# Column sums, row scaling and the first Y blocks rearranged in the setup of a graph layer with experts

**Profile.** How to read it: one execution, slowest core, us unless ns; L and a number is a source line. 1 busy time by engine, 2 the same in 40 slices (tenths; PEclk the granted TensorE clock), 3 DMA queues, 4 the chain that set the end, 5 groups by cost and what they waited for, 6 DMA issues and landing times.

```text
span 953.1 us, 15352 instructions
## 1 busy us (share of the span) xinstructions
PE 895.1 (94%) x4446; PEld 723.6 (76%) x4446; DVE 645.7 (68%) x1558; ACT 517.2 (54%) x899; POOL 311.8 (33%) x312
## 2 busy tenths in 40 slices
PE   4766799999999999999999979999999999999996
PEld 3765588888887888878888757777777777777774
DVE  3986644756877733242424388888888888888886
ACT  3665232344444321222111378888888888888885
POOL 0699235555575634374443320000000000000000
PEclk9996899999999999999999999999999999999999
DMA  9983255686584346866776765777777777777771
GB/s 285 321 255 125 100 203 206 254 279 204 188 281 163 100 164 250 274 243 250 259 265 252 283 210 185 263 263 264 264 263 263 262 265 267 268 268 269 268 268 44
DMA packets 93022, 222.98 MB, mean 234 GB/s; under 512 B 8856, under 2 KB 59568, under 8 KB 81072
## 3 DMA queue, kind: packets, MB, share of 16 engines
q1 hardware_dynamic: 86752, 211.59, 63.1%
q0 software_dynamic: 2560, 8.39, 2.2%
q10 hardware_dynamic: 3664, 2.43, 0.9%
HBM read 157.89 MB, written 64.49 MB: 233 GB/s over the span
## 4 chain that ended last, share of the span: by engine, by line
PE 81%; DVE 7%; POOL 4%; issue 4%; ACT 2%; DMA 1%; DVEq 0%; ACTq 0%; POOLq 0%
PE bank L913 11%; PE bank L915 11%; PE bank L914 11%; PE bank L1290 7%; PE bank L1277 6%; PE bank L1292 6%; PE bank L1291 6%; PE bank L1279 6%; PE bank L1278 6%; POOL col_sum L543 3%; PE bank L858 2%; PE bank L330 2%; DVE y_lo L699 2%; PE bank L1298 1%; PE bank L1287 1%
## 5 line engine op out<-in xcount | busy, mean ns | idle before, releaser
L1366 DVE TENSOR_TENSOR gated<-c_all,act_h 128x512 f32<-128x512 f32 x256 | 177.4, 693 | 50.5 <-ACT act_h L1328 47.4
L1328 ACT ACTIVATE act_h<-bank,b_sb 128x512 f32<-128x512 f32 x256 | 176.4, 690 | 63.0 <-PE bank L1279 56.2
L1371 DVE TENSOR_TENSOR g_lo<-gated,g_hi 128x512 fp32r<-128x512 f32 x256 | 175.1, 684 | 0.2
L1335 ACT ACTIVATE g_hi<-gated 128x512 fp32r<-128x512 f32 x256 | 159.2, 622 | 4.3 <-DVE gated L1366 4.3
L1262 POOL DMA_DIRECT2D out<-fin x32 | 24.3, 761 | 372.4 <-DVE fin L1379 367.3
L913 PE MATMUL bank<-y_hi,stage 128*128 128x512 f32 x256 | 111.7, 436 | 3.1 <-DVE y_lo L699 3.1
L1290 PE MATMUL bank<-g_hi,w_hi 128*128 128x512 f32 x256 | 107.4, 420 | 5.5 <-DVE g_lo L1371 5.4
L1002 POOL TENSOR_TENSOR rstd<-var_eps,neg_half 128x4 f32<-128x4 f32 x32 | 48.9, 1527 | 180.0 <-DVE var_eps L1039 179.3
L1277 PE MATMUL bank<-z_e,w_hi 128*128 128x512 f32 x256 | 103.8, 405 | 1.2 <-ACT act_h L1328 1.2
L913 PE MATMUL bank<-y,stage 128*128 128x512 f32 x256 | 104.5, 408 | 0.0
L1007 POOL TENSOR_SCALAR z<-x,mv,rstd 128x128 f32<-128x128 f32 x128 | 102.7, 817 | 3.4
(11 more groups left out here) (118 smaller groups left out, 1582.2 us busy)
## 6 DMA issues: line engine op xcount, KB each, us to landing
c_all<-c_scratch SPq DMA_DIRECT2D x64, 1024.0 KB, 8.2
s_scratch<-stage SPq DMA_DIRECT2D x14, 2048.0 KB, 8.4
stage<-s_scratch SPq DMA_DIRECT2D x14, 2048.0 KB, 8.1
z_e<-z_scratch SPq DMA_DIRECT2D x32, 512.0 KB, 7.0
z_scratch<-z_hl SPq DMA_DIRECT2D x31, 512.0 KB, 2.7
x_raw<-in_x SPq DMA_DIRECT2D x32, 256.0 KB, 7.7
x_res<-in_x SPq DMA_DIRECT2D x32, 256.0 KB, 7.2
r_e<-res_scratch SPq DMA_DIRECT2D x32, 256.0 KB, 2.7
```

The costliest lines, as they stand in the source:

```text
L1328: act.activation(v.act_h[e % R][:, :], ps_h[e % 2][:, :], ACT.Gelu, bias=v.b1_sb[:, e:e + 1]).then_inc(gelu_done, 1)
L1335: act.activation(v.g_hi[e % R][:, :], v.gated[e % R][:, :], ACT.Copy).then_inc(hi_done, 1)
L1366: dve.tensor_tensor(out=v.gated[e % R][:, :], in0=v.c_all[s][:, e, :], in1=v.act_h[e % R][:, :], op=ALU.mult).then_inc(gated_done, 1)
L1371: dve.tensor_tensor(out=v.g_lo[e % R][:, :], in0=v.gated[e % R][:, :], in1=v.g_hi[e % R][:, :].bitcast(FP32), op=ALU.subtract).then_inc(lo ...
```

**Old kernel.**

| what | value |
|---|---|
| median of three runs | 954.29 us |
| the profiled execution, time / span | 954.83 us / 953.1 us |
| TensorE (PE) busy | 895.1 us, 94% of the span |
| VectorE (DVE) busy | 645.7 us, 68% |
| ScalarE (ACT) busy | 517.2 us, 54% |
| GpSimd (POOL) busy | 311.8 us, 33% |
| mean granted TensorE clock | 0.986 of full speed |

**Task.**

```python
# x: (8, 2048, 128), adj A: (2048, 2048), W: (128, 128), all float32
xn  = (x - mean(x)) / sqrt(var(x) + 1e-5)          # layer norm over the last axis
HW  = xn @ W
An  = relu((A + A.T) * 0.5)
D   = sum(An, axis=1);  d = D ** -0.5              # 0 where D is not above 0
out = (I - d[:, None] * An * d[None, :]) @ HW      # for each of 8 batches
x   = x + relu(out)
# then: layer norm, a router over 8 experts, the best 2 of each token,
# gelu(tokens @ w1[e] + b1[e]) @ w2[e] + b2[e], added with the router's weights
```

**Change tried.** Epsilon moves into a third column of `x_mv`, and a reduction over two columns replaces the addition. GpSimd adds up columns for row blocks 14 to 8 only; for column blocks below 7, TensorE adds the later rows straight from `s_tri` with matmuls by the column of ones. GpSimd inverts jobs row by row and scales jobs 0 to 7 earlier. ScalarE scales jobs 8 to 15 as it takes them out of PSUM, with four activations instead of one. Y blocks 15 to 12 are made in the last two row steps. The operand stage of unit 1 is made between the other Y blocks instead of behind them, and TensorE turns its groups after 4, 7, 11 and 14 blocks of unit 0.

```diff
         dve.drain()
         for q in range(Q):
-            last = dve.bn_aggr(out=v.x_mv[:, q, :], in_=v.x_stats[:, q, :])
+            last = dve.bn_aggr(out=v.x_mv[:, q, 0:2], in_=v.x_stats[:, q, :])
         last.then_inc(x_mv_done, 1)
         dve.wait_ge(x_mv_done, k + 1)
-        dve.tensor_scalar(v.x_var[:, k, :], v.x_mv[:, :, 1], v.EPS, None, ALU.add).then_inc(x_var_done, 1)
+
+        dve.tensor_reduce(out=v.x_var[:, k, :], in_=v.x_mv[:, :, 1:3], axis=AX.X, op=ALU.add).then_inc(x_var_done, 1)
...
         pool.tensor_tensor(out=hw, in0=hw, in1=v.x_rstd[:, k, :, None].to_broadcast([P, Q, P]),
                            op=ALU.mult).then_inc(hw_scaled, 1)
+
+    def wait_scaled(eng, k):
+        eng.wait_ge(hw_scaled, min(k + 1, KEPT_RAW))
+        if k >= KEPT_RAW:
+            eng.wait_ge(hw_kept, k + 1)
...
         _, m = place(k)
         act.wait_ge(hw_done, k + 1)
-        act.activation(v.hw0[:, m, :], ps_p[:, :], ACT.Copy).then_inc(hw_kept, 1)
+        if k < KEPT_RAW:
+            act.activation(v.hw0[:, m, :], ps_p[:, :], ACT.Copy).then_inc(hw_kept, 1)
+        else:
+            act.wait_ge(x_rstd_done, k + 1)
+            for q in range(Q):
+                last = act.activation(v.hw0[:, m, q * P:(q + 1) * P], ps_p[:, q * P:(q + 1) * P], ACT.Identity,
+                                      scale=v.x_rstd[:, k, q:q + 1])
+            last.then_inc(hw_kept, 1)
...
     PARTS = [(8, 16), (3, 8), (0, 3)]
     STEPS = 5
+
+    EARLY_AT = ((15, 14), (13, 12))
+    EARLY = 4
+    SECOND_AT = (7, 5, 3, 0)
     JOBS = [2, 2, 2, 2, 1, 1, 1, 1, 1, 1, 1, 1, 0, 0, 0, 0]
...
         for r, j in enumerate(ROWS):
-            if 1 <= j <= MB - 2:
+            if r < 4:
+                pr.invert(pool, jobs(r))
+            for k in jobs(r - 1):
+                if k < 8:
+                    pr.scale_kept(pool, k)
+            if 4 <= r < 12:
+                pr.invert(pool, jobs(r))
+            if 8 <= j <= MB - 2:
                 add_columns(j)
-            if r in (2, 4, 8, 12):
-                first = 4 * (2, 4, 8, 12).index(r)
-                pr.invert(pool, range(first, first + 4))
-            if r == 9:
+            if r == 10:
                 root(0)
-            if r in (10, 11, 12, 13):
-                for k in range(2 * (r - 10), 2 * (r - 10) + 2):
-                    pr.scale_kept(pool, k)
             if r == 14:
                 root(1)
         root(2)
-        for k in range(8, MB):
-            pr.scale_kept(pool, k)
...
         def y_high(m):
             act.wait_ge(d_ready, part_of(m) + 1)
-            act.wait_ge(pr.hw_scaled, MB - m)
+            pr.wait_scaled(act, MB - 1 - m)
             if m < 8:
...
                 for g in range(2, 4):
                     st.high_group(act, 0, g)
-        for m in range(MB - 1, -1, -1):
+            if r >= 14:
+                for m in EARLY_AT[r - 14]:
+                    y_high(m)
+        for m in range(MB - 1 - EARLY, -1, -1):
             y_high(m)
+            if m == 10:
+                st.high_direct(act, 1)
+            if m in SECOND_AT:
+                st.high_group(act, 1, SECOND_AT.index(m))
...
                 last = pe.matmul(out, s_tri[:, block(MB - 1, k), :], v.one_col[:, :], start=True, stop=(k == MB - 2))
             if k <= MB - 3:
-                pe.wait_ge(col_added, 14 - k)
+                pe.wait_ge(col_added, 14 - max(k, 7))
             if k != MB - 2:
-                last = pe.matmul(out, v.col_sum[:, k, :], v.one_col[:, :], start=(k == MB - 1), stop=True)
+                last = pe.matmul(out, v.col_sum[:, k, :], v.one_col[:, :], start=(k == MB - 1), stop=(k >= 7))
+            for j in range(7, k, -1):
+                if j == k + 1:
+                    pe.wait_ge(relued, until_row(j))
+                last = pe.matmul(out, s_tri[:, block(j, k), :], v.one_col[:, :], start=False, stop=(j == k + 1))
             last.then_inc(col_done, 1)
...
     def vector(dve):
         dve.memset(v.deg_low[:, :, :], 0.0).then_inc(zeroed, 1)
+        dve.memset(v.x_mv[:, :, 2:3], v.EPS).then_inc(zeroed, 1)
+        dve.wait_ge(zeroed, 2)
...
             if r == 15:
                 degrees(1)
+            if r >= 14:
+                for m in EARLY_AT[r - 14]:
+                    y_low(m)
         degrees(2)
-        for m in range(MB - 1, 2, -1):
+        for m in range(MB - 1 - EARLY, -1, -1):
             y_low(m)
-        outward()
-        for m in range(2, -1, -1):
-            y_low(m)
+            if m == 10:
+                st.diagonal(dve, 1)
+                st.low_direct(dve, 1)
+            if m in SECOND_AT:
+                st.low_group(dve, 1, SECOND_AT.index(m))
+            if m == 3:
+                outward()
...
             if ks and i in (6, 9):
                 pr.project(pe, ks[i // 9])
-            if ahead and i in S_AT and S_AT.index(i) < st.n_groups(u + 1):
-                st.turn_group(pe, u + 1, S_AT.index(i))
+            s_at = S_AT if u else (4, 7, 11, 14)
+            if ahead and i in s_at and s_at.index(i) < st.n_groups(u + 1):
+                st.turn_group(pe, u + 1, s_at.index(i))
             if i in (8, 11) and gates_in(u):
...
             if u:
                 evict(u - 1)
-            if ahead:
+            if ahead and u:
                 st.high_direct(act, u + 1)
...
                     for w in gates_in(u)[0:1]:
                         copy_gate(w)
-                if ahead and g < st.n_groups(u + 1):
+                if u and ahead and g < st.n_groups(u + 1):
                     st.high_group(act, u + 1, g)
...
             if u:
                 mid(u - 1)
-            if ahead:
-                if u == 0:
-                    st.diagonal(dve, 1)
+            if ahead and u:
                 st.low_direct(dve, u + 1)
             for g in range(4):
-                if ahead and g < st.n_groups(u + 1):
+                if u and ahead and g < st.n_groups(u + 1):
                     st.low_group(dve, u + 1, g)
```

More of the change, by code:

```diff
@@ L125, in gnn_moe_kernel @@
         v.x_stats = sb("x_stats", [P, Q, 6], FP32, at)
-        v.x_mv = sb("x_mv", [P, Q, 2], FP32, at)
+        v.x_mv = sb("x_mv", [P, Q, 3], FP32, at)
         v.x_var = sb("x_var", [P, U, Q], FP32, at)
@@ L246, in project_program @@
     hw_kept = sem("hw_kept")
-    pr.hw_scaled = hw_scaled = sem("hw_scaled")
+    hw_scaled = sem("hw_scaled")
+    KEPT_RAW = 8
     y1_made = sem("y1_made")
@@ L364, in project_program @@
     pr.scale_kept, pr.scale_by_d, pr.turn_x, pr.copy_x, pr.project = scale_kept, scale_by_d, turn_x, copy_x, project
-    pr.keep, pr.scale, pr.high, pr.low = keep, scale, high, low
+    pr.keep, pr.scale, pr.high, pr.low, pr.wait_scaled = keep, scale, high, low, wait_scaled
     return pr
```

**Estimate beforehand.** GpSimd's column sums were taken to bound the end of setup, TensorE everything after. Sums near 88 us plus some 16 us for unit 0 start unit 1 near 104 us, 9 us sooner: 945.5 us, range 941.0 to 950.5.

**After the run.** The kernel needs nearly the same time, 0.18% less.

The changed kernel takes 951.75 us (median of 12 runs, 950.14 to 953.73) where the kernel before, run beside it, takes 953.63 us (12 runs, 952.58 to 954.54). The ratio is 0.9982, 95% interval 0.9973 to 0.999: 0.18% faster, about 1.7 to 1.9 us. The forecast was 945.5 us, 8.8 us less than the 954.29 us that the kernel before then stood at.

What follows compares the result with a forecast made beforehand.

Steps and rivals of the forecast that it cites:

- GpSimd's column sums hold the end of the setup, and all that is won there arrives: End of setup: last GpSimd column sum ends at 85.12 us; TensorE is full from unit 1, so setup gains arrive whole.
- Low parts of Y cost 0.66 us each once GpSimd is idle, instead of 1.14: VectorE after the column sums: 12 remaining low parts of Y cost about 8 us instead of 17.
- With stage 1 made between the Y blocks, unit 0 takes some 16 us: First graph unit: bound by TensorE, 48 matmuls, about 14 at 0.43 us and the rest at 0.23, some 16 us.
- The column sums end near 88 us, 2 to 3 us later than before, with some 22 more one-column matmuls at half speed and two more Y blocks ahead of the last row: End of setup: added TensorE matmuls and early Y blocks make the column sums end 2 to 3 us later.
- Of that slip, the part of the Y blocks: Last setup rows: two more Y blocks ahead of the last row share the 2 to 3 us slip; no separate size given.
- The rows slip by 1 to 2 us because ScalarE waits for inverses: Late setup rows: ScalarE waits for GpSimd's inverse, needs four instructions, 1 to 2 us; 1.5 us on each of eight rows gives 957.

**Why the prediction was wrong.**

The change was forecast to win 9 us, 945.5 us, and won 1.9: 951.75 against 953.63 us. The main cause is the column sums on TensorE. With them moved off GpSimd, the last three columns became 24 float32 products in a row, 48 recorded instructions of 0.213 us at half clock, 10.24 us in which everything behind them waits. With the column sums alone put back on GpSimd the kernel took 943.1 us, 11.4 us below the runs of before beside it and 8.65 us below the changed kernel; the chain of 12 instructions that was left took 2.56 us.

- **GpSimd's column sums hold the end of the setup, and all that is won there arrives.** Right as far as it goes. In the kernel before, the last product was released by GpSimd's sum that ended at 85.12 us, and the evictions of unit 0 and unit 31 moved by nearly the same amount, 3.3 and 3.2 us. But the last sum takes 0.45 us; it was late because GpSimd scaled projections in front of it, 2.03 us from 82.68 us on. The change takes this scaling away as well. With the sums left on GpSimd and the rest of the change in place, the last one was done at 80.70 us and nobody waited for it. So moving them to TensorE was not needed.
- **Low parts of Y cost 0.66 us each once GpSimd is idle, instead of 1.14.** Nearly right: two of them take 1.42 us and three 2.08 us in the changed kernel, with GpSimd idle, 0.69 to 0.71 us each. The Trainium skill, "GPSIMD Engine Reference", section "Specifications", says that GpSimd shares its SBUF interfaces with VectorE and contends with an instruction that has two SBUF inputs; by that rule the trace agrees, as this instruction reads two whole tiles from SBUF, and took 1.14 us, the mean of 13 most of which ran beside GpSimd's scaling, and 0.66 to 0.71 without it.
- **With stage 1 made between the Y blocks, unit 0 takes some 16 us.** Right: 16.2 us instead of 25.5. This is where the change wins, 9.3 us, and the run with the sums back on GpSimd has 15.3 us.
- **The column sums end near 88 us, 2 to 3 us later than before, with some 22 more one-column matmuls at half speed and two more Y blocks ahead of the last row.** This is the step that failed. They end at 93.4 us, 7.6 us later than the 85.8 us of before. The prediction gave its matmuls no time of their own. The count fits the new products of columns 3 to 0 (4 + 5 + 6 + 7 = 22, of 28 in all), but a float32 product is recorded as two instructions, each 0.213 us at half clock. The 18 new ones behind row 0 alone add 36 instructions, 7.7 us, where the whole slip was put at 2 to 3 us. The trace of before had the price in sight: two recorded instructions for each product with `col_sum`, 0.59 us for the last pair. The missing 5.4 us at the start of unit 0 (93.4 against 88) are nearly all of the missing 5.7 us at its end (3.3 us won against 9).
- **Of that slip, the part of the Y blocks.** Two to three microseconds would have covered them alone. The chain starts 3.1 us later than before (83.18 against 80.06 us), and two things hold it at once: the products of column 3 stand in front of row 0's transposes, which start at 81.00 us instead of 78.85, and VectorE makes two low parts in front of row 0's add. With the column sums back on GpSimd the transposes came at 78.95 us and the chain still at 82.84, 2.8 us later than before, behind the low parts. Without early Y blocks it came at 82.33 us behind the transposes, so leaving them out gives back only 0.7 us against a run of nearly the same clock.
- **The rows slip by 1 to 2 us because ScalarE waits for inverses.** Smaller than that. The wait is there, 4.01 us at projection 8 where the kernel before had none, but the next rows absorb most of it: row 1's add comes at 79.54 us instead of 79.02. With the scaling given back to GpSimd the time was 951.48 us, 0.3 us below the changed kernel and 3.0 us below the runs of before beside it, so these waits are not the main loss; up to about 1 us for them stays open.

The scaling in front of the last sum, in GpSimd's timeline of the kernel before:

```profile
82.68 2.03 POOL L300 TENSOR_TENSOR hw<-hw,x_rstd 128x512 f32<-128x512 f32 x2
```

The wait at projection 8, in ScalarE's timeline of the changed kernel, and the inverse that it waited for, in GpSimd's:

```profile
47.58 1.14 ACT L350 ACTIVATE hw<-bank,x_rstd 128x128 f32<-128x128 f32 x4 [4.01 <-POOL x_rstd L294]
```

```profile
46.48 1.01 POOL L294 TENSOR_TENSOR x_rstd<-x_var,neg_half 128x4 f32<-128x4 f32 x1
```

That the medians show 1.9 us where two traces show 3.3 is put down to scatter, which is not shown to be all of it. The profiled execution of before was 1.2 us above its median (954.83 against 953.63), that of the changed kernel 0.6 us below (951.15 against 951.75), and two executions of one setup program lay 4.4 us apart, with different clocks, at the end of unit 0. In another trace, with a longer fall of the clock near 560 us, the part behind the graph was 2.1 us longer. The medians of the kernel before were 953.63, 954.52 and 954.8 us in three comparisons. How often each course of the clock occurs was not measured.

**What to carry to other kernels.**

Before work is moved to TensorE because TensorE has room, lay out its products in the order in which they can start, count them in recorded instructions at the clock of that stretch, and ask which of them stand behind the last input: 8.9 us of sums on GpSimd, spread over seven rows, became 28 products, and 18 of them, 7.7 us, stood at the one place where nothing overlaps. A product of one column is not small when it has a weight tile of its own: in float32 it took 0.43 us at half clock, as long as one of the graph's matmuls of 512 columns. Ask too whether the work to be moved is slow or only stands behind other work: with the scaling gone, the same sums on GpSimd kept nobody waiting. And an edit of several parts is best taken apart: here the other parts together won 11.4 us, and the move of the column sums took 8.65 us of it back by the medians of the two kernels, 9.5 us by their gains over before (11.4 and 1.9).

**What the runs showed of the hardware.**

- A float32 product with 128x128 weights and a single column is recorded as two instructions and costs 0.213 us for each at half clock, 0.111 us at full clock. The Trainium skill, "TensorE: Matmul & The Clock Gate", section "LDWEIGHTS (loading the stationary operand)", gives the loading of weights as columns / 1.2 in ns, from which 107 ns for 128 columns is an estimate, and says that it follows the columns of the weights. The cost at full clock agrees with that figure; at half clock the measured one is double and decides.
- The clock fell while TensorE ran one-column products back to back: from 0.111 to 0.213 us an instruction between 86 and 88 us, in the run with unread products in the idle times before. The chain had then run for 2 us or more; the idle time in front of it was 1.23 us. The same page of the Trainium skill, section "What's actually happening", says that the clock is set by how busy the array has been recently. Here the records of TensorE stood back to back and the clock fell all the same.
- Two executions of one setup program differ by 4.4 us at the end of unit 0, with granted clocks of 0.83 and 0.59 against 0.81 and 0.50 in the stretches 70 to 80 and 80 to 90 us.
- Behind an idle time of 2.8 us near 560 us TensorE's clock fell to half for some 3 us in one execution (0.83 in the stretch 560 to 570 us) and for some 6 us in another (0.66); in the second the part of the span behind the graph took 2.1 us more.
